# Relative edge positions in the attention loop: read back from DRAM into SBUF instead of broadcast into PSUM by TensorE

### Which function is being tuned?

```python
loop = jnp.arange(n)
src = jnp.concatenate([edge_index[0], loop])
dst = jnp.concatenate([edge_index[1], loop])
xl = (x @ Wl).reshape(n, H, C)
xr = (x @ Wr).reshape(n, H, C)
m = xl[src] + xr[dst]
e = jax.nn.leaky_relu(m, NEG_SLOPE)
logits = jnp.einsum('ehc,hc->eh', e, att)
amax = jax.ops.segment_max(logits, dst, num_segments=n)
ex = jnp.exp(logits - amax[dst])
denom = jax.ops.segment_sum(ex, dst, num_segments=n)
alpha = ex / (denom[dst] + 1e-16)
out = jax.ops.segment_sum(alpha[:, :, None] * xl[src], dst, num_segments=n)
```

### What was edited?

`spread` and its semaphore `rl_ps`, and the bf16 identity, are gone. `rel_bf` is stored to DRAM once (`rel_d`, 100 KB), and `load_block`, which runs once for 4 rows of tiles, also loads the positions of those rows, 4,000 bytes, into each of the 128 partitions of a work tile. `turn_matrix` reads bf16 from SBUF there instead of float32 from PSUM. The head-wise attention weights get a semaphore of their own (`heads_ok`), which `logits` waits for.

```diff
--- before.py
+++ after.py
@@ -171,6 +171,7 @@
 
         xl_d = nc.dram_tensor("xl_d", [N, D], F32).ap()
         xr_d = nc.dram_tensor("xr_d", [N + EPAD, D], F32).ap()
+        rel_d = nc.dram_tensor("rel_d", [ROWS, CHAINS * TE], BF16).ap()
         typ_d = nc.dram_tensor("typ_d", [CHAINS, ROWS * TE], BF16).ap()
         conv_d = nc.dram_tensor("conv_d", [N, D], F32).ap()
         x1_d = nc.dram_tensor("x1_d", [N, D], F32).ap()
@@ -239,7 +240,6 @@
         norm = sb("norm", [P, 3, 2, 4])
         self_logit = sb("self_logit", [P, 4 * QUADS, H])
         ident = sb("ident", [P, P])
-        ident_bf = sb("ident_bf", [P, P], BF16)
         ones = sb("ones", [P, P])
         w_lr = sb("w_lr", [D, 2 * D])
         att_b = sb("att_b", [P, D])
@@ -300,7 +300,7 @@
         lg_ps, arg_ok, tb_ps, ex_ok, v_ok, es_ok, ec_ps, ec_cp = (
             sem("lg_ps"), sem("arg_ok"), sem("tb_ps"), sem("ex_ok"), sem("v_ok"), sem("es_ok"),
             sem("ec_ps"), sem("ec_cp"))
-        rl_ps = sem("rl_ps")
+        heads_ok = sem("heads_ok")
         qt_ps, qt_cp, qp_ps, ql_cp, qr_cp, qm_ok = (
             sem("qt_ps"), sem("qt_cp"), sem("qp_ps"), sem("ql_cp"), sem("qr_cp"), sem("qm_ok"))
         zero_ok, zero_out, join_in, join_arg, join_exp, join_ok, join_out = (
@@ -443,8 +443,8 @@
             at = n % TYPE_GROUPS * BLOCK * TE // 2
             return work[n // TYPE_GROUPS][:, at:at + BLOCK * TE // 2].bitcast(BF16).rearrange("p (i e) -> p i e", i=BLOCK)
 
-        def relative(i):
-            return psum[2 + i % 2][0:LANES, 0:CHAINS * TE]
+        def relative(b):
+            return work[(7, 11)[b % 2]][:, 0:BLOCK * CHAINS * TE // 2].bitcast(BF16)
 
         def turned_pick(h, i):
             k, s = (9, i % 3) if h == 0 else ((10, 10, 12)[i % 3], (0, 1, 0)[i % 3])
@@ -616,6 +616,9 @@
                 if b >= 2:
                     sp.wait_ge(arg_ok, (b - 1) * BLOCK)
                 sp.dma_start(drop_t[:, b % 2, :, :], drop_d[rows].rearrange("i c h p -> (c h) i p")).then_inc(block_in[b % 2], 16)
+                if b >= 2:
+                    sp.wait_ge(pt_ok, (b - 1) * BLOCK)
+                sp.dma_start(relative(b), rel_d[rows].rearrange("i w -> (i w)").partition_broadcast(P)).then_inc(block_in[b % 2], 16)
 
             def load_own(q):
                 if q >= 3:
@@ -648,6 +651,8 @@
             sp.dma_start(rowt_d[TILES_E:TILES_E + 1, :], far_row[:, :]).then_inc(rowt_out, 16)
             sp.wait_ge(dlast_out, 16)
             sp.dma_start(dlast_b, dlast_d.partition_broadcast(P)).then_inc(dlast_in, 16)
+            sp.wait_ge(pos_ok, 2)
+            sp.dma_start(rel_d, rel_bf[:, :, :].rearrange("i c e -> i (c e)")).then_inc(drop_out, 16)
             for q in range(QUADS):
                 if q + 3 < QUADS:
                     load_own(q + 3)
@@ -656,6 +661,7 @@
             end = addresses(sp, end_at[0:1, 0:1])[0]
             sp.dma_start(w_d[0][bass.ds(end, P), :], work[15][:, 0:WIDE]).then_inc(zero_out, 16)
             sp.wait_ge(nodes_ready, 1)
+            sp.wait_ge(drop_out, 16 * H + 16)
             for i in range(3):
                 load_windows(sp, i)
                 if i < 2:
@@ -997,14 +1003,9 @@
                 if half == 1:
                     last.then_inc(mx_ps, 1)
 
-            def spread(i):
-                if i >= 2:
-                    pe.wait_ge(pt_ok, i - 1)
-                pe.matmul(relative(i), ident_bf[0:ROWS, i:i + 1].to_broadcast([ROWS, LANES]),
-                          rel_bf[:, :, :].rearrange("r c e -> r (c e)"), start=True, stop=True).then_inc(rl_ps, 1)
-
             def logits(i):
                 pe.wait_ge(lr_ok, i + 1)
+                pe.wait_ge(heads_ok, 1)
                 if i:
                     pe.wait_ge(ex_ok, i)
                 for c in range(CHAINS):
@@ -1049,13 +1050,9 @@
                     weigh(q // 3 - 1)
             pe.wait_ge(ql_cp, QUADS)
             pe.wait_ge(qr_cp, QUADS)
-            pe.wait_ge(pos_ok, 2)
-            spread(0)
-            spread(1)
             mix(0, 0)
             mix(0, 1)
             mix(1, 0)
-            spread(2)
             for i in range(ROWS + 1):
                 if i + 1 < ROWS:
                     mix(i + 1, 1)
@@ -1067,8 +1064,6 @@
                     mix(i + 2, 0)
                 if i < ROWS:
                     turn_back(i)
-                if i + 3 < ROWS:
-                    spread(i + 3)
             end_stage(pe, 1)
 
 
@@ -1630,7 +1625,6 @@
             for c in range(CHAINS):
                 lanes = slice(c * RELS, (c + 1) * RELS)
                 st.did(dve.tensor_scalar(type_of[lanes, :], lane_p[lanes, :], float(-c * RELS), None, ALU.add))
-            st.did(dve.tensor_copy(ident_bf[:, :], ident[:, :]))
             st.did(dve.memset(no_rank[:, :], 0.0))
             st.did(dve.memset(drops[:, :, :], 0.0))
             st.did(dve.memset(exp_arg[:, :, :], 0.0))
@@ -1726,7 +1720,7 @@
                 for h in range(H):
                     rows = slice(h * C, (h + 1) * C)
                     last = dve.tensor_copy(att_heads[rows, c, c * H + h:c * H + h + 1], att_c[rows, :])
-            st.did(last)
+            last.then_inc(heads_ok, 1)
 
             def attend(m, m_quad, to):
 
@@ -1746,10 +1740,11 @@
                 dve.tensor_copy(pick[:, :, 0:1], of_row(slot_open, i)).then_inc(es_ok, 1)
 
             def turn_matrix(i):
-                dve.wait_ge(rl_ps, i + 1)
+                b = i // BLOCK
+                dve.wait_ge(block_in[b % 2], 32 * (b // 2 + 1))
                 if i >= 3:
                     dve.wait_ge(mx_ps, i - 2)
-                row = relative(i).rearrange("p (c e) -> p c e", c=CHAINS)
+                row = relative(b)[0:LANES, i % BLOCK * CHAINS * TE:(i % BLOCK + 1) * CHAINS * TE].rearrange("p (c e) -> p c e", c=CHAINS)
                 for h in range(2):
                     last = dve.tensor_scalar(turned_pick(h, i), row, lane_two[0:LANES, h:h + 1], None, ALU.is_equal)
                 last.then_inc(pt_ok, 1)
@@ -1766,7 +1761,7 @@
                 lg, arg, seg, gap = logit_t, exp_arg[:, k, :], seg_max[:, k, :], drop_t[:, b % 2, i % BLOCK, :]
                 carried = seg_max[:, 1 - k, TE:TE + 1]
                 dve.wait_ge(lg_ps, i + 1)
-                dve.wait_ge(block_in[b % 2], 16 * (b // 2 + 1))
+                dve.wait_ge(block_in[b % 2], 32 * (b // 2 + 1))
                 if i >= 2:
                     dve.wait_ge(tb_ps, i - 1)
                 for to in (run_max[:, 0:1], lg[:, 0:1]):
```

### What does the profiler show before the change?

How to read it: one execution, slowest core, us unless ns; L and a number is a source line. 1 busy time by engine, 2 the same in 40 slices (tenths; PEclk the granted TensorE clock), 3 DMA queues, 4 the chain that set the end, 5 groups by cost and what they waited for, 6 DMA issues and landing times.

```text
span 3245.8 us, 64818 instructions
## 1 busy us (share of the span) xinstructions
PE 2853.5 (88%) x16743; PEld 2064.0 (64%) x16743; DVE 2510.2 (77%) x7658; ACT 1718.9 (53%) x4118; POOL 1694.1 (52%) x2037
## 2 busy tenths in 40 slices
PE   4998799999948887999799999799989999978887
PEld 4898687777735554888455555478855555546665
DVE  5999788878759888888677777544457777758998
ACT  2555233433324444999566666444446666645665
POOL 1110577666602222677777777412267777745555
PEclk9999899999979999999899999899999999989999
DMA  7999677777748886899333333289943333329997
GB/s 178 269 272 274 162 186 187 181 180 180 179 101 246 241 241 211 284 292 292 119 104 104 104 104 103 81 282 298 300 127 103 104 104 104 103 82 323 343 333 258
DMA packets 750592, 627.80 MB, mean 193 GB/s; under 512 B 75517, under 2 KB 631022, under 8 KB 750222
## 3 DMA queue, kind: packets, MB, share of 16 engines
q1 hardware_dynamic: 570164, 392.82, 43.0%
q0 software_dynamic: 54208, 130.20, 14.3%
q10 hardware_dynamic: 125850, 100.61, 9.9%
HBM read 389.20 MB, written 234.13 MB: 192 GB/s over the span
## 4 chain that ended last, share of the span: by engine, by line
POOL 24%; DMA 19%; DVE 17%; issue 14%; PE 11%; ACT 8%; ACTq 3%; SPq 3%; DVEq 0%; POOLq 0%
POOL work L915 23%; DMA w_d<-work 14%; ACT work L1419 4%; PE bank L1205 3%; PE bank L1212 3%; DMA work<-w_d 2%; DVE work L1799 2%; DVE work L1733 2%; DVE work L1735 2%; DVE self_logit L1737 2%; ACTq L468 2%; DVE work L1944 1%; ACT work L1411 1%; DVE work L1945 1%; ACTq L429 1%
## 5 line engine op out<-in xcount | busy, mean ns | idle before, releaser
L2058 DVE SCALAR_TENSOR_TENSOR work<-bank,coef,work 128x128 f32<-128x128 f32 x2400 | 674.6, 343 | 242.6 <-ACT work L1453 238.4
L1158 PE MATMUL bank<-basis_s,work 128*128 128x512 f32 x1600 | 756.1, 595 | 1.5 <-ACT work L1446 1.5
L873 POOL DMA_INDIRECT work<-xl_d,slot_src x400 | 386.9, 967 | 238.7 <-issue 189.3
L915 POOL DMA_INDIRECT work<-x_d,slot_src x400 | 383.2, 958 | 126.4 <-issue 121.7
L915 POOL DMA_INDIRECT work<-h_d,slot_src x400 | 383.7, 959 | 123.9 <-issue 121.7
L1453 ACT ACTIVATE work<-bank,coef 128x128 f32<-128x128 f32 x800 | 294.0, 367 | 224.9 <-PE bank L1158 224.9
L1158 PEld LDWEIGHTS bank<-basis_s,work 128*128 128x128 f32 x1600 | 274.5, 191 | 196.6 <-issue 192.9
L1169 PEld LDWEIGHTS bank<-work 128*126 128x126 f32 x1600 | 208.5, 190 | 101.6 <-issue 100.9
L1212 PEld LDWEIGHTS bank<-work 128*128 128x128 f32 x1552 | 204.3, 192 | 96.6 <-issue 91.8
L887 POOL DMA_DIRECT2D conv_d<-work x99 | 74.0, 751 | 320.8 <-DVE work L1947 311.9
L1205 PE MATMUL bank<-work,loop_s 128*128 128x512 f32 x392 | 210.0, 618 | 33.3 <-ACT work L1493 32.7
(11 more groups left out here) (274 smaller groups left out, 6607.8 us busy)
## 6 DMA issues: line engine op xcount, KB each, us to landing
w_d<-work SPq DMA_DIRECT2D x800, 62.5 KB
work<-in_x_dram SPq DMA_DIRECT2D x194, 256.0 KB, 4.3
work<-x_d SPq DMA_DIRECT2D x194, 256.0 KB, 4.5
work<-xr_d SPq DMA_DIRECT2D x400, 112.0 KB
work<-w_d SPq DMA_DIRECT2D x398, 64.0 KB, 3.4
work<-w_d ACTq DMA_DIRECT2D x390, 64.0 KB, 3.5
xl_d<-work SPq DMA_DIRECT2D x97, 256.0 KB, 3.0
xr_d<-work SPq DMA_DIRECT2D x97, 256.0 KB, 3.6
```

Source lines behind the costliest of these rows:

```text
L873: pool.indirect_dma_start(gathered(i)[:, c, :], None, xl_d, bass.IndirectOffsetOnAxis(ap=slot_src[:, a:a + 1], axis=0)).then_inc(e_in[i % ...
L915: pool.indirect_dma_start(quad(0, i % 3)[:, c, :], None, (x1_d, h1_d)[l], bass.IndirectOffsetOnAxis(ap=slot_src[:, a:a + 1], axis=0)).then ...
L1158: pe.matmul(psum[YBANKS[k % 5]][:, :], quad(1, i % 2)[:, c, :], basis_s[:, l, :, :].rearrange("k b n -> k (b n)"), start=True, stop=True). ...
L2058: ins = dve.scalar_tensor_tensor(o, psum[YBANKS[k % 5]][:, b * D:(b + 1) * D], coef[:, i, l, c, b:b + 1], o, ALU.mult, ALU.add)
```

### How fast was the old version?

| what | value |
|---|---|
| time, median of 3 | 3248.2 us (3247.68 to 3248.86) |
| profiled execution | 3247.68 us, span 3245.8 us |
| busy share of the span | TensorE 88%, VectorE 77%, ScalarE 53%, GpSimd 52% |
| DMA, whole span | 627.80 MB, mean 193 GB/s |
| DMA queue of SyncE (q1) | 392.82 MB, 43.0% of 16 engines |
| `turn_matrix` (L1754) | first at 347.1 us, last at 901.0 us |

### Did it help?

The edit cost 0.92% of the run time.

The kernel after the change takes 3274.43 us (median of 5 runs, 3268.5 to 3284.71) against 3247.68 us before (5 runs, 3244.05 to 3248.86): ratio 1.0092, 95% interval 1.0074 to 1.0111, so 26.7 us slower. The profiled execution of the kernel after took 3273.11 us, its span is 3271.3 us.

The account below looks back on a forecast made before the run. The prediction took store latency to pace the attention loop. 23 x 2.2 = 50 us for loads in the loop and some 3 us at its start, two thirds taken, gave about +35 us: 3283 us, range 3225 to 3325.

Parts of the forecast that it names:

- The loads cost, they do not slip into idle DMA time: Attention loop: loads of 512 KB ahead of their row's stores delay them, about +35 us in all; slower at 0.63.
- The prediction's rival: Attention loop: loads fit the 23% idle DMA time, TensorE and VectorE win 0.2 to 0.4 us a row, 3218 us; faster 0.28.
- One load delays the stores behind it by 2.2 us, and only the chain of stores paces the loop: Attention loop: 512 KB at 235 GB/s delays stores about 2.2 us; the chain of waits runs only through stores to w_d.
- 23 x 2.2 us, two thirds of it: Attention loop: 23 loads cost 50 us; part absorbed by earlier TensorE and VectorE and a draining queue, leaving about +35 us.
- The start: Loop's start: two loads hold back the first comparison and the later windows, some 3 us.
- VectorE gains some 0.6 us a row and TensorE some 0.2 us, and I book nothing: Attention loop: cheaper comparisons and a removed broadcast matmul lie off the chain of stores, so nothing is booked.

### Why was the prediction right, and where its mechanism was wrong?

The prediction was 3283 us, range 3225 to 3325, slower at 0.63; measured were 3274.43 us, 0.92% or 26.7 us slower, beyond the interval of 0.74% to 1.11%.

**Main cause, shown.** The 23 loads of 512 KB inside the loop. Without them the kernel takes 0.9992 (0.9972 to 1.0012) of the time before; with them added to the unchanged kernel, 1.0101 (1.0062 to 1.0140). Their bytes are most of it: the same 23 loads with an eighth of the bytes leave 1.0023 (1.0004 to 1.0043). Each load takes 1.9 us of all 16 DMA engines (128 packets of 4,000 bytes, 236 ns each), which were already 0.76 busy over the loop and rose to 0.81. What is issued around a load then lands later, and TensorE idles before every fourth row, for 31.1 us in place of 10.6 us in all.

**"The loads cost, they do not slip into idle DMA time": right.** The prediction's rival was that 23% of idle DMA time takes them in. It does not: the windows next behind a load land 5.80 us after issue in place of 4.55 us, and TensorE waits for just those.

**"One load delays the stores behind it by 2.2 us, and only the chain of stores paces the loop": the failed step.** The stores part holds in kind. The stores next behind a load flew 1.3 to 1.7 us longer (SyncE's first 6.08 us in place of 4.75 us) and not 2.2 us, and the stores do hold the loop: with two stores of a chain in flight the kernel before took 0.9937 of its time. What fails is "only". The loads act through the windows too, which the chain of waits left out. They are the transfers that TensorE's `mix` waits for (in 51.6 of the 55.7 us of its pauses of over 0.2 us there), and the profile books most of this wait as "issue". With two stores in flight in both kernels the loads still cost 0.8%.

Nor did the place of the load in a queue decide it. Moved behind the stores of its turn, but still ahead of the next windows, it gave 1.0095; moved from SyncE's to GpSimd's queue 1.0136, with windows that flew 6.47 us in the rows behind it. The Trainium skill, "DMA: Bandwidth & Descriptors", section "Issuing engines are not separate DMA queues", says that DMAs of SyncE, ScalarE and GpSimd end up on the same 16 engines and interleave; by that rule the other queue could not help, and the 1.0136 agrees.

**"23 x 2.2 us, two thirds of it": size about right, by luck of the fraction.** The 2.2 us of delay were 1.3 to 1.7 us for the stores and 1.25 us for the windows, and the load's own engine time was 1.9 us by its packets. The loop grew by 22.4 / 23 = 0.97 us a load; with the loads added to the unchanged kernel it was 1.0101, that is 33 us or 1.4 us a load (0.9 to 2.0 by the interval). The two thirds were a guess, and the reason given for them, that TensorE and VectorE reach their work earlier, is not what the runs show: that relief was worth nothing measurable. The start, put at 3 us before that fraction, cost 1.0 us.

**"VectorE gains some 0.6 us a row and TensorE some 0.2 us, and I book nothing": right, and TensorE's account shows where it went.** The comparison fell from 732 to 490 ns, so 0.48 us a row, a little less than put down. The Trainium skill, "VectorE: DVE Perf Modes", section "Why PSUM operands drop a tier", says that a PSUM operand bars the mode that reads through both SBUF ports. The trace agrees in direction, the form with the SBUF source being faster by 242 ns; but its type changed with it, from float32 to bf16, and no run separates the two. VectorE's time went into idle time. TensorE's work in the loop, 503.1 us busy before, is 480.4 us without broadcasts and without loads: 22.7 us freed, 0.23 us a row. With the loads the same matmuls take 499.9 us, 19.5 us more, as the granted clock falls from 2.4 to 1.2 GHz after some of its pauses (1.00 before a pause of 2.51 us, 0.50 behind it; 0.95 over the loop against 1.00). Ten such falls lie in the loop before its last rows, all behind a pause of 1.8 to 3.3 us, and none in the loop without loads. Idle time grew from 44.8 us before to 70.4 us. The sum is 499.9 - 503.1 + 70.4 - 44.8 = 22.4 us, the growth of the loop. So what the removed broadcasts freed was lost nearly whole to the lower clock, and on top came the longer pauses.

**Open.** What lengthens the windows' flight is not isolated. It is not the short time between their issue and their use alone: with two stores in flight they were issued 9.1 us ahead of their `mix` in place of 5.2 us, flew 8.6 us in place of 4.6 us, and still came last. Whether SyncE's queue or the shared engines hold them back then, no run tells. The eighth of the bytes left about a quarter of the loss, with an interval that holds an eighth too, so whether a DMA has a fixed cost here was not settled. Whether the same engine time in smaller pieces would cost less is open as well: the two kernels that cut the load into rows had packets of 1,000 bytes and 2.4 and 2.6 times the engine time (4.6 and 5.0 against 1.9 us for four rows).

### What carries over to other kernels?

Before work is moved from a compute engine to DMA, look at what the loop waits for, not at how much of the DMA engines is idle: here, at a share of 0.76, a load of 1.9 us of engine time added 1.25 to 1.7 us to the flight of the transfers next behind it, and the loop waited for these. Issuing the waited-for transfers earlier need not help, as their flight can grow by as much. Read a wait named "issue" on an engine that consumes loaded tiles as a possible landing, and set the landing times against the start of the work; the chain of waits names one transfer and can hide its neighbour. And price a pause of TensorE with the clock behind it: against the same kernel without the loads, 19.5 us of the loop went to the lower clock and 70.4 - 50.8 = 19.6 us to longer idle time.

### What did the runs show of the hardware?

In the kernel that loads the positions row by row, packets of 1,000 bytes, read 128 times from one row in DRAM, took 145 ns each in the mean, while those of 1,024 bytes of the windows in the same loop took 71 ns; in the kernel after, the block load's 4,000 bytes took 236 ns. Cutting a broadcast load into pieces made the same bytes cost 2.4 times the engine time. The medians are closer, 49, 46 and 162 ns: slow packets make the difference, and a quarter of the 1,000-byte ones took 185 ns or more. Whether the odd size, the source or the smaller piece is the reason was not tried. The mean also varies from kernel to kernel: the same 4,000-byte packets took 214 ns with the loads added to the unchanged kernel and 303 ns with the load behind the stores.
